# Single-head query copies, earlier weight loads and twenty constant products in a post-norm transformer block

## The chip, the cores and the metric

The kernel runs on the eight cores of one Trainium2 chip. Core 2b+h computes half h of batch row b; no core waits for another. The metric is the device time of one execution in microseconds, set by the slowest core.

## What is computed

Post-norm attention and a post-norm mixture of experts. The parts that matter:

```python
x = L0_attn_x   # (4, 1024, 256)
# attention, 16 heads of width 16, block-sparse mask (blocks of 128: own block, and global blocks)
scores = einsum('bhqd,bhkd->bhqk', q * scale, k) + mask
x = layernorm(x + softmax(scores) @ v @ w_out.T + b_out)
# 64 routed experts of hidden width 64, top 8 of a softmax router, and 2 shared ones of width 512
x = layernorm(x + sum_e gate_e * (silu(x @ w1_e + b1_e) @ w2_e + b2_e) + shared(x))
```

Each core has 512 queries and all 1024 keys of its batch row.

## The kernel before

One program in raw form: each engine has its own instruction stream, in an order written out by hand, and semaphores between them. Every product is made in 16-bit halves: a value is split into a high part (ScalarE) and a low part (the vector engine, `scalar_tensor_tensor`), and three products (high-high, high-low, low-high) are summed.

**Front.** SP loads weights and tokens in five DMAs (L359). ScalarE and the vector engine split them (`input_high` L452, `input_low` L618), eight steps, of which the last (`OUT_STEP`, the output weights) is made late. Bias rows and the small inputs (`rwraw`, `b2raw`, `bcol`) are loaded from ScalarE's queue (L472 to L475). POOL splits the bias rows in two pieces (`split_bias`, L400 to L404) and makes the identity (L419, L421). TensorE makes six projections (L898, each closed by a bias product, L914): keys and queries of two head groups. The results are evicted by `qk_high` (ScalarE) and `qk_low` (vector engine).

**Stacks.** A score product takes two heads at a time over 32-row places that hold high, high and low parts. So the evicted rows are copied within SBUF by DMA: keys into `ks` (`stack_keys`, L344), queries into `qz` (`stack_queries`, L353), in four groups (`STACK_GROUPS`): quad 0 first pair, quad 0 second pair, quad 1, quads 2 and 3. Each quad is four heads. In `qz` the other head's rows must be zero: the eviction makes the two copies, each masked by `hm` (L462, L629), and both are copied, zeros and all.

**Maxima, scores.** For each quad, 12 products (L983, L987) give row maxima, which the vector engine reduces (L655). `rows` transposes them (L995, L997), the vector engine makes their high and low parts (L663 to L669), and SP writes them as two rows into `qz` (L369, `qz<-mrl`). Only then may the quad's scores (L1030) start. TensorE's order is fixed: 24 maxima (`MAX_LEAD`: quads 0 and 1) and the first `rows` are placed ahead of the first scores, with half value projections (L889) between them. Then follow scores, exponentials (ScalarE L502), value sums (L1056), transposes back (L1004, L1122) and into features (L1013), the output projection, the first layer norm (`nmr` L741, then `y` on ScalarE L531), and 40 chunks of expert products with `up` and `down`, dense on TensorE to the end.

**Expert weights.** Ten groups of 1 MB. Two raw buffers `graw`; POOL loads (L396) and splits the first six groups, four pieces each: scale (L429), high (L432), low (L435, a subtraction of two SBUF tensors). The other four are split later by ScalarE and the vector engine. The loads of groups 0 and 1 stand in POOL's stream: the first after the first bias piece, the second after the key copies.

**Small lows.** After the last quad's row maxima, near 70 us, the vector engine makes the low parts of the output weights (L618), of the router weights (`rwl`, L634) and of the second bias (L636); then come the normalisation of quad 1 and the feature transposes that wait for it.

Of the kernel before, what the change touches and what calls it, by code (L numbers as in the profile page):

```python
# [6 lines left out]
NH, HD = 16, 16  # L7
# [4 lines left out]
def post_ln_block_kernel(  # L12
# [28 lines left out]
    ALU = mybir.AluOpType  # L41
# [110 lines left out]
    with ctx:  # L152
# [3 lines left out]
        def sem(name):  # L156
# [21 lines left out]
        hm = sb("hm", [128, 2])  # L178
# [19 lines left out]
        qmh, qml = (xkf.bitcast(f16)[:, 4 * Q * r:4 * Q * r + 4 * Q].rearrange("p (c e n) -> p c e n", c=2, e=2)  # L198
                    for r in range(2))
# [3 lines left out]
        b2h, b2l = (braw[:, 2 * Q + D // 2 * r:2 * Q + D // 2 * r + D // 2].bitcast(f16) for r in range(2))  # L203
# [8 lines left out]
        rwraw, b2raw = sb("rwraw", [128, KD, E])[:, :, :], sb("b2raw", [128, D])[:, :]  # L212
# [31 lines left out]
        s_hm = sem("head_masks_set")  # L244
# [5 lines left out]
        s_split = sem("ffn_weight_split_steps")  # L250
        s_late = [sem(f"last_ffn_weights_loaded{r}") for r in range(2)]
# [5 lines left out]
        STACK_LOADS = [6, 3, 3, 6]  # L257
        POOL_LOADS = [0, 3, 3, 0]
# [32 lines left out]
        SETUP_DVE = 5  # L291

        evicted = [sum(1 if p[0] else 2 for p in PROJECTIONS[:n + 1]) for n in range(len(PROJECTIONS))]
# [52 lines left out]
        def stack_queries(engine, group, signal):  # L346

            _, pairs = STACK_GROUPS[group]
            done = 3 * pairs[-1] + 2
            for part, places, ready in ((qmh, (0, 1), s_qkh), (qml, (2,), s_qkl)):  # L350
                engine.wait_ge(ready, evicted[done])
                for to, rows, quads, pair in stack_rows(group, places):
                    engine.dma_start(qz[to, quads, pair, :, :], part[rows, pair, :, :]).then_inc(signal, 16)  # L353
# [40 lines left out]
        def _(pool):  # L394
# [3 lines left out]
            def split_bias(cols, n):  # L398
# [12 lines left out]
            pool.wait_ge(s_pool, 1)  # L411
            pool.wait_ge(s_blo, 2 * 16)
# [4 lines left out]
            pool.wait_ge(s_pool, 2)  # L417
            split_bias(slice(B_OUT, BW), 1)
            pool.memset(ident[:, :], 0.0).then_inc(s_pool, 1)  # L419
            pool.wait_ge(s_pool, 3)  # L420
            pool.affine_select(out=ident[:, :], in_=ident[:, :], compare_op=ALU.not_equal, fill=1.0,  # L421
                               base=0, pattern=[[-1, 128]], channel_multiplier=1).then_inc(s_pool, 1)

            def split_group(g):
                src, high, low = graw[g % 2], gh[:, g, :], gl[:, g, :]
                done = 3 * NP * g
                pool.wait_ge(s_raw[g % 2], 16 * (g // 2 + 1))
# [12 lines left out]
            pool.wait_ge(s_pool, 4)  # L440
# [7 lines left out]
        def _(act):  # L448
# [5 lines left out]
            def qk_high(n):  # L454
                act.wait_ge(s_prj, n + 1)
                is_key, c, h = PROJECTIONS[n]
                if is_key:
                    act.activation(kh[:, c, X_HALF[h]], ps[:, n, :], ACT.Copy, scale=SQ / (SX * SW)).then_inc(s_qkh, 1)
                else:
                    act.wait_ge(s_hm, 8)  # L460
# [876 lines left out]
```

## Time and profile before

| | us |
|---|---|
| median of three runs | 220.59 (219.92 to 222.27) |
| the profiled execution | 218.38 |
| span of its slowest core (core 2) | 216.6 |
| span of the other seven | 204.1 to 209.2 |

The profiled core (core 2): TensorE busy 186.0 us (86%), vector engine 129.0, ScalarE 108.9, POOL 77.9. The chain that ended last is 75% TensorE, 11% DMA and 8% vector engine.

How to read it: the profile shows one core at a time, times from its span's start. A timeline row gives start, duration of the stretch, engine, line, operation, output and inputs, the number of instructions, and in brackets how long the engine was idle just before and what ended that. "SPq" and "ACTq" are DMA issues, with the time that the issue took. `xk` stands for the evicted queries too (they share its place), `braw` for the high parts of the second bias and of the row maxima, and `kl` for the normalised attention. The granted clock is TensorE's, as a share of 2.4 GHz: 0.50 is 1.2 GHz.

### The profile page before, as it was taken

The page shows a single profiled execution, that of the slowest core. Times are in us where ns is not written, and L with a number is a line of the kernel's source. Part 1 is how long each engine was busy: PE and PEld are TensorE (multiplying, and loading weights), DVE is VectorE, ACT ScalarE, POOL GpSimd, SP SyncE. Part 2 cuts the span into 40 slices and gives each one's busy share as a digit, 9 for nine tenths or more (in the row PEclk, how much of TensorE's full clock was granted, in tenths as well). Part 3 has the DMA queues.
Part 4 walks back from the last instruction along what each step waited for, and adds up shares of the span by engine and source line. Part 5 has one row for each costly group of instructions (what it writes and reads, how often), then busy time and mean ns, then how long its engine had stood idle before and what let it go on. Part 6 is the DMA issues. An engine that isn't in the chain of part 4 may idle for free.

```text
span 216.6 us, 4264 instructions; the slowest of 8 cores (204.1 to 216.6 us)
## 1 busy us (share of the span) xinstructions
PE 186.0 (86%) x1740; PEld 125.3 (58%) x1740; DVE 129.0 (60%) x254; ACT 108.9 (50%) x171; POOL 77.9 (36%) x100
## 2 busy tenths in 40 slices
PE   0399754939999469997999999999999999999990
PEld 0146533516665337585867666666666666666680
DVE  4486962947796950116475543669777844444474
ACT  0638110235767305246795745666668544444452
POOL 6299998989999999100000000000000000000000
PEclk9999996797999955599999999999999999999998
DMA  5926799952324050500000189992580800000002
GB/s 90 296 73 219 164 244 215 242 154 103 113 88 171 27 185 12 194 3 0 3 0 3 24 198 211 213 236 115 197 185 18 186 3 0 0 3 0 0 3 97
DMA packets 8155, 23.21 MB, mean 107 GB/s; under 512 B 1268, under 2 KB 2036, under 8 KB 6856
## 3 DMA queue, kind: packets, MB, share of 16 engines
q1 hardware_dynamic: 6304, 13.72, 26.9%
q0 software_dynamic: 1392, 8.98, 13.1%
q8 instruction: 14, 0.23, 0.5%
q10 hardware_dynamic: 440, 0.24, 0.4%
q14 instruction: 5, 0.04, 0.1%
HBM read 19.11 MB, written 0.66 MB: 91 GB/s over the span
## 4 chain that ended last, share of the span: by engine, by line
PE 75%; DMA 11%; DVE 8%; ACT 1%; SPq 1%; issue 1%; DVEq 0%; ACTq 0%
PE ps L889 50%; PE ps L1030 6%; PE ps L1056 5%; DMA qz<-xk 4%; PE ps L898 4%; DMA qz<-mrl 3%; DMA xk<-x_keys 3%; PE ps L983 2%; DVE rwl L634 2%; PE ps L1043 2%; DVE xk L629 1%; SPq L353 1%; PE ps L987 1%; PE ps L1195 1%; PE ps L1004 1%
## 5 line engine op out<-in xcount | busy, mean ns | idle before, releaser
L889 PE MATMUL ps<-gh,probs 128*128 128x256 f16 x320 | 54.3, 273 | 0.0
L889 PE MATMUL ps<-xh,gh 128*128 128x512 f16 (+1 forms) x172 | 47.8, 364 | 0.7 <-ACT xh L514 0.7
L545 ACT ACTIVATE wa<-ps,bcol 128x512 f32<-128x512 f32 x40 | 27.3, 686 | 34.5 <-PE ps L889 34.5
L889 PE MATMUL ps<-gl,probs 128*128 128x256 f16 x160 | 43.6, 273 | 0.0
L889 PEld LDWEIGHTS ps<-gh,probs 128*128 128x128 f16 x320 | 31.3, 98 | 11.3
L502 ACT ACTIVATE probs<-ps 128x1024 f32<-128x1024 f32 (+1 forms) x24 | 22.3, 952 | 25.5 <-PE ps L1043 14.2
L655 DVE TENSOR_REDUCE mx<-ps 128x2 f32<-128x512 f32 x32 | 20.4, 683 | 11.8 <-PE ps L983 11.7
L435 POOL TENSOR_TENSOR gl<-graw,gh 128x512 f16<-128x512 f32 x24 | 26.9, 1146 | 0.0
L889 PE MATMUL ps<-xh,gl 128*128 128x512 f16 (+1 forms) x86 | 24.3, 364 | 0.0
L889 PEld LDWEIGHTS ps<-xh,gh 128*128 128x128 f16 x172 | 16.6, 98 | 11.2 <-ACT xh L514 1.2
L775 DVE TENSOR_TENSOR probs<-xk,probs 128x512 f16<-128x512 f32 x32 | 21.9, 685 | 0.1
L556 ACT ACTIVATE probs<-xk 128x512 f16<-128x512 f32 x32 | 20.0, 624 | 2.8 <-DVE xk L770 2.8
L770 DVE TENSOR_TENSOR xk<-wa,qz 128x512 f32<-128x512 f32 x16 | 11.1, 692 | 14.4 <-ACT wa L545 14.4
L1030 PE MATMUL ps<-qz,ks 128*128 128x64 f16 (+2 forms) x176 | 16.4, 244 | 3.3 <-DMA qz<-mrl 3.3
L983 PE MATMUL ps<-ks,qz 128*128 128x256 f16 x64 | 12.4, 306 | 6.5 <-DMA qz<-xk 5.3
L889 PEld LDWEIGHTS ps<-gl,probs 128*128 128x128 f16 x160 | 15.7, 98 | 1.8
L432 POOL TENSOR_SCALAR gh<-graw 128x512 f16<-128x512 f32 x24 | 14.6, 629 | 0.0
L429 POOL TENSOR_SCALAR graw<-graw 128x512 f32<-128x512 f32 x24 | 14.1, 616 | 1.0 <-DMA graw<-w_ffn 0.9
L898 PE MATMUL ps<-xh,wah 128*128 128x512 f16 (+2 forms) x20 | 6.0, 345 | 9.0 <-ACT xh L452 9.0
L889 PEld LDWEIGHTS ps<-xh,gl 128*128 128x128 f16 x86 | 8.4, 98 | 8.9
L1030 PEld LDWEIGHTS ps<-qz,ks 128*128 128x128 f16 x176 | 10.2, 108 | 5.4 <-DMA qz<-mrl 3.5
L1056 PE MATMUL ps<-probs,vs 128*17 128x64 f32 (+2 forms) x352 | 13.3, 295 | 0.0
(155 smaller groups left out, 270.0 us busy)
## 6 DMA issues: line engine op xcount, KB each, us to landing
graw<-w_ffn POOLq DMA_DIRECT2D x8, 1024.0 KB, 5.2
qz<-gate_rows SPq DMA_DIRECT2D x8, 512.0 KB, 6.9
ks<-gate_rows SPq DMA_DIRECT2D x4, 512.0 KB, 15.1
graw<-w_ffn SPq DMA_DIRECT2D x2, 1024.0 KB, 5.5
xk<-x_keys SPq DMA_DIRECT2D x2, 512.0 KB, 8.1
qz<-xk SPq DMA_DIRECT2D x3, 256.0 KB, 10.2
wa<-w_attn SPq DMA_DIRECT2D x2, 256.0 KB, 6.7
wa<-w_attn SPq DMA_DIRECT2D x1, 512.0 KB, 10.2
```

What stands on the lines that cost most here:

```text
L432: pool.tensor_scalar(high[:, cols], src[:, cols], 1.0, 1.0, ALU.mult, ALU.mult).then_inc(s_split, 1)
L435: pool.tensor_tensor(low[:, cols], src[:, cols], high[:, cols], ALU.subtract).then_inc(s_split, 1)
L502: act.activation(probs[unit % 2][:, 2 * c:2 * c + 2, 0:w], ps[:, score_bank(n, 0):score_bank(n, 0) + 2, 0:w], ACT.Exp, scale=HD**-0.5 / SQ ...
L545: act.activation(hs[c % 4], ps[:, c % U_BANKS, :], ACT.Silu, bias=bcol[:, c:c + 1], scale=1.0 / (SX * SW)).then_inc(s_silu, 1)
L556: act.activation(hh[c % 4], hc[c % 4], ACT.Copy).then_inc(s_hh, 1)
L655: dve.reduce_max(dst, src, axis=AX.X).then_inc(s_free, 1)
L775: dve.tensor_tensor(hl[c % 4], hc[c % 4], hh[c % 4], ALU.subtract).then_inc(s_hl, 1)
L889: last = pe.matmul(dst, s, m, start=start and n == 0, stop=stop and n == len(terms) - 1, skip_group_check=skip)
L898: pe.matmul(ps[:, n, dst], (wah, wal)[a][:, k, col0:col0 + 128], (xh, xl)[b][:, k, tokens], start=start and k == 0 and a == b == 0, stop=F ...
L983: last = pe.matmul(ps[:, bank, 256 * (t % 2):256 * (t % 2) + 256], qz[:, q, c, e, TB * t:TB * t + TB], keys, start=True, stop=True)
L1030: last = pe.matmul(ps[:, score_bank(n, e), dst:dst + w], ks[:, q, c, TB * i:TB * i + TB], qz[:, q, c, e, src:src + w], start=q < NQ - 1 or ...
L1056: last = pe.matmul(ps[32 * g:32 * g + HD + 1, SUMS, dst:dst + w], vs[:, i, 4 * q + g, :], probs[unit % 2][:, g, src:src + w], start=u == 0 ...
```

## The change

The evicted queries are no longer masked: one eviction for both heads of a pair. The vector engine zeroes all of `qz` at its start, and `stack_queries` copies each head's 16 rows into its own half. The copies are spread over three queues. The loads of weight groups 0 and 1 go to SP, right behind the inputs; POOL's first own load is group 2, inside the split of group 1. POOL makes the identity before the bias pieces. The eighth input split and the small lows go ahead of the projections' evictions. TensorE multiplies the constant tile `ones` twenty times before its first projection. `b2h`, `b2l` get tiles of their own, and `rwraw`, `b2raw` lie in `probs`.

```diff
-        hm = sb("hm", [128, 2])
...
-        qmh, qml = (xkf.bitcast(f16)[:, 4 * Q * r:4 * Q * r + 4 * Q].rearrange("p (c e n) -> p c e n", c=2, e=2)
-                    for r in range(2))
+        qh, ql = (xkf.bitcast(f16)[:, 2 * Q * r:2 * Q * r + 2 * Q].rearrange("p (c n) -> p c n", c=2)
+                  for r in range(2))
...
-        STACK_LOADS = [6, 3, 3, 6]
-        POOL_LOADS = [0, 3, 3, 0]
+        STACK_LOADS = [6, 6, 6, 9]
+        POOL_LOADS = [3, 3, 3, 0]
...
+        WARM_UPS = 20
...
-        def stack_queries(engine, group, signal):
+        def stack_queries(engine, group, signal, heads=(0, 1)):
...
+                for e in heads:
+                    first = 64 * (q0 // 2) + 32 * e
+                    rows = slice(first, first + 32) if len(quads) == 2 else slice(first + q0 % 2, first + 32, 2)
+                    for r in places:
+                        to = slice(PAIR * r + HD * e, PAIR * r + HD * e + HD)
+                        engine.dma_start(qz[to, quad, pair, e, :], part[rows, pair, :]).then_inc(signal, 16)
...
@@ def _(sp): @@
+            for g in range(2):
+                sp.dma_start(graw[g][:, :], w_ffn[g, :, :]).then_inc(s_early[g], 16)
             stack_keys(sp, 0, s_stk[0])
-            for group in range(len(STACK_GROUPS)):
-                if group == len(STACK_GROUPS) - 1:
-                    stack_keys(sp, group, s_stk[group])
-                stack_queries(sp, group, s_stk[group])
+            sp.wait_ge(s_qzero, 1)
+            stack_queries(sp, 0, s_stk[0], (0,))
+            stack_queries(sp, 1, s_stk[1])
+            stack_keys(sp, 3, s_stk[3])
+            stack_queries(sp, 3, s_stk[3])
...
@@ def _(pool): @@
             split_bias(slice(0, B_OUT), 0)
-            load_group(0)
-            pool.memset(qz[KROWS:128, :, :, :, :].rearrange("p q c e n -> p (q c e n)").bitcast(f32), 0.0)\
-                .then_inc(s_pool, 1)
...
+                    if g == 1 and n == 0:
+                        load_group(2)
...
-                if g + 2 < NG:
+                if g >= 1:
                     load_group(g + 2)
...
+            pool.wait_ge(s_qzero, 1)
+            stack_queries(pool, 0, s_key[0], (1,))
             for group in range(1, len(STACK_GROUPS) - 1):
                 stack_keys(pool, group, s_key[group])
-            load_group(1)
...
@@ def _(act): @@
-            for step in range(VALUE_STEP + 1):
+            for step in range(OUT_STEP + 1):
                 input_high(step)
+            act.wait_ge(s_small, 3 * 16)
+            act.activation(rwh[:, :, :], rwraw, ACT.Copy, scale=SW).then_inc(s_smh, 1)
+            act.activation(b2h, b2raw, ACT.Copy, scale=SW).then_inc(s_smh, 1)
             for n in range(6):
                 qk_high(n)
-            for n in range(4):
+            values(0)
+            stack_queries(act, 2, s_stk[2])
+            for n in range(1, 4):
                 values(n)
...
@@ def _(dve): @@
-            for row in range(0, 128, 32):
-                for e in range(2):
-                    dve.memset(hm[row:row + 32, e:e + 1], SQ / (SX * SW) * (row // 32 % 2 == e)).then_inc(s_hm, 1)
...
+            dve.memset(qz[:, :, :, :, :].rearrange("p q c e n -> p (q c e n)").bitcast(f32), 0.0).then_inc(s_qzero, 1)
...
-            for step in range(VALUE_STEP + 1):
+            for step in range(OUT_STEP + 1):
                 input_low(step)
+            small_lows()
             for n in range(6):
                 qk_low(n)
...
-                    if q == NQ - 1:
-                        input_low(OUT_STEP)
-                        small_lows()
...
@@ def _(pe): @@
+            pe.wait_ge(s_init, 1)
+            for _ in range(WARM_UPS):
+                pe.matmul(ps[:, 7, :], ones[:, 0:128], ones[:, :], start=True, stop=True)
             pe.wait_ge(s_high, 2)
             projection(0, 0, ((0, 0),), True)
```

The key evictions are as before; `qk_high` and `qk_low` of a query now are one instruction each.

## Rows read from the trace of the kernel before

**Rows 1.** the spans of the cores: span in us, mean granted TensorE clock
```profile
core 2: 216.6 us, clock 0.933
...
core 5: 209.2 us, clock 0.971
```

**Rows 2.** timeline of core 0: start, us, engine, line, operation
```profile
22.32 0.60 PE L983 MATMUL ps<-ks,qz 128*128 128x256 f16 x4 [0.95 <-POOL ident L421]
...
28.29 2.48 DVE L655 TENSOR_REDUCE mx<-ps 128x2 f32<-128x512 f32 x4 [2.06 <-PE ps L983]
...
44.96 1.03 PE L1030 MATMUL ps<-qz,ks 128*128 128x512 f16 x2 [6.86 <-DMA qz<-mrl]
```

**Rows 3.** DMA issues (core 2): count, KB each, median us to landing
```profile
graw<-w_ffn POOLq DMA_DIRECT2D x8, 1024.0 KB, 5.2
...
qz<-xk SPq DMA_DIRECT2D x3, 256.0 KB, 10.2
...
qz<-xk SPq DMA_DIRECT2D x6, 64.0 KB, 2.1
...
bcol<-hidden_bias ACTq DMA_DIRECT2D x1, 20.0 KB, 8.9
```

**Rows 4.** timeline of core 5, 26 to 50 us
```profile
27.23 0.60 PE L983 MATMUL ps<-ks,qz 128*128 128x256 f16 x4 [2.62 <-issue]
...
49.58 1.03 PE L1030 MATMUL ps<-qz,ks 128*128 128x512 f16 x2 [5.71 <-DMA qz<-mrl]
```

**Rows 5.** timeline of core 2, 71 to 78 us
```profile
71.57 5.16 DVE L634 SCALAR_TENSOR_TENSOR rwl<-rwraw,rwh 128x128 f16<-128x128 f32 x1
...
72.09 4.48 POOL L435 TENSOR_TENSOR gl<-graw,gh 128x512 f16<-128x512 f32 x4
...
77.84 1.09 PE L1013 MATMUL ps<-ident,kl 128*128 128x128 f32 x4 [5.05 <-DVE kl L683]
```

**Rows 6.** timeline of core 0, 72 to 85 us
```profile
72.58 0.63 PE L1013 MATMUL ps<-ident,kl 128*128 128x128 f32 x4 [1.02 <-DVE kl L683]
...
84.15 0.66 PE L1122 MATMUL ps<-ident,braw 128*128 128x128 f32 x4
```

**Rows 7.** the chain that ended last (core 2): start, us, what
```profile
95.78 0.59 PE ps L1122 x4
```

**Rows 8.** core 2 by stage: busy by engine (instructions), clock, DMA share, GB/s
```profile
80.00:90.00 10.00, 10.00 (x107) 6.13 (x106) 0.38 (x1) 4.69 (x5) 7.20 (x9) 0.50 0.30 105
```

**Rows 9.** timeline of core 0, 11 to 26 us
```profile
11.59 0.63 ACT L452 ACTIVATE wah<-wa 128x512 f16<-128x512 f32 x1 [0.69 <-DMA wa<-w_attn]
...
14.82 3.51 POOL L415 MEMSET qz<- 32x4096 f32 x1
...
18.54 1.41 DVE L629 SCALAR_TENSOR_TENSOR xk<-ps,hm,xk 128x512 f16<-128x512 f32 x2 [0.86 <-ACT xk L462]
...
18.85 6.46 SPq L353 DMA_DIRECT2D qz<-xk  x9
```

**Rows 10.** timeline of core 0, TensorE's first products
```profile
8.48 1.13 PE L898 MATMUL ps<-xh,wah 128*128 128x512 f16 x2 [8.48 <-ACT xh L452]
...
9.40 1.06 PE L898 MATMUL ps<-xh,wal 128*128 128x512 f16 x2
```

**Rows 11.** timeline of core 5, first layer norm
```profile
87.69 4.49 POOL L435 TENSOR_TENSOR gl<-graw,gh 128x512 f16<-128x512 f32 x4
...
93.03 0.16 DVE L741 SCALAR_TENSOR_TENSOR nmr<-mv,rstd 128x1 f32<-128x1 f32 x1
```

**Rows 12.** timeline of core 0, first layer norm
```profile
84.11 4.49 POOL L435 TENSOR_TENSOR gl<-graw,gh 128x512 f16<-128x512 f32 x4
...
88.83 0.16 DVE L741 SCALAR_TENSOR_TENSOR nmr<-mv,rstd 128x1 f32<-128x1 f32 x1
```

**Rows 13.** timeline of core 5, POOL's first weight splits
```profile
30.25 2.36 POOL L429 TENSOR_SCALAR graw<-graw 128x512 f32<-128x512 f32 x4
...
42.08 2.35 POOL L429 TENSOR_SCALAR graw<-graw 128x512 f32<-128x512 f32 x4 [1.81 <-DMA graw<-w_ffn]
```

More of the change, by code:

```diff
@@ L197, in post_ln_block_kernel @@
         xkf, waf = (w[:, :, :].rearrange("p k n -> p (k n)") for w in (xk, wa))
-        qmh, qml = (xkf.bitcast(f16)[:, 4 * Q * r:4 * Q * r + 4 * Q].rearrange("p (c e n) -> p c e n", c=2, e=2)
-                    for r in range(2))
+        qh, ql = (xkf.bitcast(f16)[:, 2 * Q * r:2 * Q * r + 2 * Q].rearrange("p (c n) -> p c n", c=2)
+                  for r in range(2))
         hc = [xkf[:, Q * r:Q * r + Q] for r in range(4)]
         hs = [waf[:, Q * r:Q * r + Q] for r in range(4)]
-        b2h, b2l = (braw[:, 2 * Q + D // 2 * r:2 * Q + D // 2 * r + D // 2].bitcast(f16) for r in range(2))
+        b2h, b2l = (sb(f"b2_{part}", [128, D], f16)[:, :] for part in ("high", "low"))
         mrh = braw[0:16, 2 * Q + D:2 * Q + D + TB // 2].bitcast(f16)
@@ L250, in post_ln_block_kernel @@
         s_split = sem("ffn_weight_split_steps")
+        s_early = [sem(f"first_ffn_weights_loaded{r}") for r in range(2)]
         s_late = [sem(f"last_ffn_weights_loaded{r}") for r in range(2)]
@@ L291, in post_ln_block_kernel @@
         SETUP_DVE = 5
-        evicted = [sum(1 if p[0] else 2 for p in PROJECTIONS[:n + 1]) for n in range(len(PROJECTIONS))]
+        WARM_UPS = 20
+        evicted = [n + 1 for n in range(len(PROJECTIONS))]
         block = ctx.enter_context(nc.Block())
@@ L344, in stack_keys @@
                     engine.dma_start(ks[to, quads, pair, :], part[rows, pair, :]).then_inc(signal, 16)
-        def stack_queries(engine, group, signal):
-            _, pairs = STACK_GROUPS[group]
+        def stack_queries(engine, group, signal, heads=(0, 1)):
+            quads, pairs = STACK_GROUPS[group]
+            q0, c0 = quads[0], pairs[0]
+            quad = slice(q0, q0 + 2) if len(quads) == 2 else q0
+            pair = slice(c0, c0 + 2) if len(pairs) == 2 else c0
             done = 3 * pairs[-1] + 2
-            for part, places, ready in ((qmh, (0, 1), s_qkh), (qml, (2,), s_qkl)):
+            for part, places, ready in ((qh, (0, 1), s_qkh), (ql, (2,), s_qkl)):
                 engine.wait_ge(ready, evicted[done])
-                for to, rows, quads, pair in stack_rows(group, places):
-                    engine.dma_start(qz[to, quads, pair, :, :], part[rows, pair, :, :]).then_inc(signal, 16)
+                for e in heads:
[4 more added lines that the diff above has]
+                        engine.dma_start(qz[to, quad, pair, e, :], part[rows, pair, :]).then_inc(signal, 16)
         @block.sync
@@ L456, in qk_high @@
                 is_key, c, h = PROJECTIONS[n]
[L457 to L460, printed above, removed]
[L461 to L462 removed]
+                dst = kh[:, c, X_HALF[h]] if is_key else qh[:, c, :]
+                act.activation(dst, ps[:, n, :], ACT.Copy, scale=SQ / (SX * SW)).then_inc(s_qkh, 1)
             def values(n):
@@ L604, in _ @@
             dve.memset(ones_out[:, :], SC).then_inc(s_init, 1)
-            for row in range(0, 128, 32):
-                for e in range(2):
-                    dve.memset(hm[row:row + 32, e:e + 1], SQ / (SX * SW) * (row // 32 % 2 == e)).then_inc(s_hm, 1)
             dve.memset(gx[:, :, :, :], -3.0e38).then_inc(s_gx, 1)
@@ L621, in qk_low @@
                 is_key, c, h = PROJECTIONS[n]
[L622 to L630 removed]
+                high, low = (w[:, c, X_HALF[h]] if is_key else w[:, c, :] for w in ((kh, kl) if is_key else (qh, ql)))
+                dve.wait_ge(s_qkh, n + 1)
+                dve.scalar_tensor_tensor(low, ps[:, n, :], SQ / (SX * SW), high, ALU.mult, ALU.subtract)\
+                    .then_inc(s_qkl, 1)
             def small_lows():
```

47 lines of the change are left out of this document (18 added, 29 removed).

## The prediction

> **What bounds the kernel now.** I read the spans of the eight cores first, because the metric is the slowest of them. The profiled execution took 218.38 us, its slowest core 216.6, so 1.8 us lie around the span; the median of the three runs is 220.59, and all runs lie between 219.92 and 222.27. Core 2 is slowest, core 5 follows at 209.2 [rows 1], and the other six end earlier. So there are two questions: what makes core 2 an outlier, and what all cores share.
>
> The timeline of core 0 shows what they share [rows 2]. The first of the 24 maxima products that are placed ahead of the scores starts at 22.32. The vector engine then reduces one maximum after another, with one hole of 2.06 us in which the next copies have not landed, and TensorE has nothing left at 38.10. It waits 6.86 us, to 44.96, for the two rows of row maxima (`qz<-mrl`). They leave SP's queue behind the stack copies of the last two quads, and the page's list of DMA issues shows why that is long: the large query copies land 10.2 us after issue, the small early ones after 2.1 [rows 3]. Core 5 shows the same picture later: 27.23, ready at 43.87, waiting 5.71 to 49.58 [rows 4].
>
> The timeline of core 2 around 70 us shows the outlier [rows 5]. The small low part of the router weights (`rwl`, L634), in which both tensors read are in SBUF, lasts 5.16 us, over the whole run of four subtractions on POOL (L435, 4.48 us, also reading SBUF). The next feature transposes wait 5.05 us on TensorE for what follows on the vector engine. In core 0 the same wait is 1.02 us [rows 6]. From these transposes to the last back-transposes core 2 needs 95.78 - 77.84 = 17.94 us [rows 5, 7], core 0 only 84.15 - 72.58 = 11.57 [rows 6], and the table by stage says why: core 2's granted clock is 0.50 there, the 1.2 GHz level [rows 8]. So core 2 lost 4.0 us to the stall and 6.4 to the clock; without both it would end at 206.2, below core 5.
>
> **The change part by part.** The deciding core is then core 5, from 209.2.
>
> *Weights of groups 0 and 1 behind the inputs, on SP.* In core 0 the last input has landed by 11.59 [rows 9]. One megabyte takes 5.2 us from issue to landing alone [rows 3], so two in a row end at about 11.6 + 2 x 5.2 = 22 at worst, and at about 19 if the two overlap. The copies of group 0 queue behind them. They are issued only as the evictions finish (the first queries at 18.85 [rows 9]) and have landed by 22.32 today [rows 2]. So the first maxima move by 0 to +2 us here, and in core 5, whose inputs come later, by 0 to +4 with the same sum. What it buys is that the two megabytes no longer fall between 14 and 32, where the stack copies are.
>
> *Single heads' queries.* The two masked evictions per query tile become one: the vector pair that took 1.41 us [rows 9] becomes about 0.7, twice, and as much on ScalarE. The query copies carry half the bytes (the zeros stay in place) in twice as many DMAs: 24 instead of 12, of which SP issues 15, POOL 3 and ACT 6. SP's keys and queries are 21 DMAs instead of 18. Nine query issues took it 6.46 us [rows 9], 0.72 each, so core 0's SP ends near 18 + 21 x 0.72 = 33 to 34, about as today (half as many rows in each DMA should make it less; I leave that out). ScalarE's six hold it some 4 us between its first two value evictions; the values are needed only when the scores begin, ten us later, which covers it; uncovered they would delay the scores by those 4 us. POOL's three hold back its keys and splits by about 2. The zeroing goes to the vector engine: POOL's 4096-column memset took 3.51 us [rows 9]. The first real product comes at 8.48 and needs ScalarE alone [rows 10]; the vector engine's setup is short, so the wait for the inputs covers the memset; uncovered it would cost 3.5. On POOL that memset, and both weight loads ahead of the splits, go.
>
> *Small lows and the output weights' low part early.* Three vector instructions leave the place near 70 us (1.02 us of TensorE's wait in core 0, 5.05 in core 2) and go between the input lows and the query evictions, where POOL's bias subtraction can hold them, with the query evictions queued behind. ScalarE makes their high parts there too and first waits for the small loads, the last of which lands 8.9 us after its issue [rows 3], near 14 if issued near 5; the key evictions wait behind it. Together I cost this at 0 to +2 us. The saved eviction time (1.4 us) pays for that, so I take zero for the start of the maxima, with -2 and +4 as bounds. The 1.0 us is gained later.
>
> *Twenty constant products.* Two of the first products take 9.40 - 8.48 = 0.92 us, 0.46 each [rows 10], the 1.2 GHz level. Twenty take between 9.2 us and half of that. They start when the vector engine has set `ones`, its second instruction; were that at 3 us, they would end between 7.6 and 12.2. The real products start at 8.48 in core 0 [rows 10]. That saves up to 2 us of slow products or delays them by up to 3.7; but the bias pieces and the low parts, which come from POOL and the vector engine, are then late next. I take zero.
>
> *The wait for the row maxima.* Core 0's 24 maxima without their hole need 38.10 - 22.32 - 2.06 = 13.7 us [rows 2]. In core 5 this gives 27.2 + 13.7 = 40.9 for the first scores, instead of 49.58: -8.7. With the wait alone gone it is -5.7. The row copies have to land by then too: in core 0, SP's last issue near 34 and 2.1 us of landing give 36, and 22.3 + 13.7 is 36.0, so there is no reserve. I take -8.5. With the 1.0 us, core 5 stands at 209.2 - 9.5 = 199.7.
>
> **What is late next.** In the first layer norm `nmr` (L741) is again a vector instruction of the same kind with both tensors in SBUF. In core 5 it runs at 93.03, and POOL's last run of four subtractions spans 87.69 to 92.18 [rows 11]; in core 0 it is 88.83 against 84.11 to 88.60 [rows 12]. So today it comes just after, by 0.8 and 0.2 us. The change moves it by 9.5, to 83.5. POOL moves less: core 5's splits begin at 30.25 and lose 1.81 to a late load [rows 13]. That wait goes, and the start comes up to 3 us earlier, since the loads and the memset ahead of it are gone but three query copies come in. I take -4, bounds -1.8 and -5. The last subtractions then span 83.7 to 88.2, and `nmr` falls at their start. Held to their end like `rwl`, it comes at about 88.4, and core 5's gain shrinks to 4.6: 204.6. The stall is bounded by 0 and 4.5 us; the trace has one full example and I take it, as `rwl` is the nearest row. With 1.8 around the span: 206.4 us.
>
> **Rivals.**
> (a) The stall does not come, because `nmr` slips ahead of the run, or POOL is faster: 199.7 + 1.8 = 201.5; an earlier start of the maxima takes up to 2 off. For it: both shifts are only known to some 2 us, and the run covers under half of POOL's period. Against: eight cores, and one hit suffices. Or `nmr` gets in after the first of the four subtractions, 4.49 / 4 = 1.1 us [rows 11]: 202.6. Against that: `rwl` did not get in between the four [rows 5].
> By the Trainium skill's page "SBUF — State Buffer", section "Who interferes with whom", a vector instruction with two SBUF inputs is held for one whole GpSimd instruction that reads SBUF. By that rule it is the 202.6; the trace agrees that it is held, and has it held for four.
> (b) The stall comes and TensorE's clock falls as it did in core 2: up to 6.4 on top, 206.4 to 212.8. For it: core 2's own case [rows 5, 8]. Against: in today's layer norm TensorE waits too, for `nmr` among others, and the one full loss of clock in the rows followed 5.05 us of waiting, longer than this stall.
> (c) The weights hold the copies, or many small copies hold the row maxima: the wait moves and most of the gain is given back. Each us by which the first maxima slip beyond +4 costs one: at 8 to 12 us, 213 to 220.
> (d) Slower than before: the same place, but the weights and inputs share the memory of all eight cores, and core 5's two megabytes, issued behind late inputs, land so late that its maxima start beyond 27.2 + (216.6 - 199.7) = 44 us. That is the point at which it decides; 47 would give 224.5 with the stall not reached. Nothing in the rows is so slow.
> (e) The warm-up does not do what it says: the clock falls again before the inputs arrive. That costs nothing against today, since the products start slow today.
>
> **How the numbers follow.** Stall without clock loss (203 to 210): 0.42, the forecast, 206.4. No stall 0.17, or a stall of one subtraction 0.08 (together 198 to 203). Stall with clock loss (210 to 214): 0.13. Gain mostly given back (214 to 222.8): 0.13. Slower: 0.07. The range 199 to 214 leaves out about 0.2. About 1% is what a measurement of this kernel can tell from no change, that is 218.4 to 222.8. Faster: 0.42 + 0.17 + 0.08 + 0.13 + 0.05 of the part up to 218.4 = 0.85; same 0.08; slower 0.07.
>
> **What would show it.** The first `qz<-mrl` wait under 2 us and the first scores near 37 (core 0) to 41 (core 5) show the main step. No `rwl` near 70 us, and no low clock after it, show the second. `nmr` lasting several us beside L435 shows the stall; 0.16 us refutes it. First maxima after 30 in most cores would make the forecast wrong, as would first products still at 0.43 us if they then set the evictions.

## The result, and the profile after

The changed kernel takes 205.76 us in the median of four executions (205.21 to 207.51), the kernel before 220.25 beside it (219.56 to 222.27): a ratio of 0.934, interval 0.926 to 0.943. The forecast was 206.4 in a range of 199 to 214. The profiled execution took 205.21, its slowest core 203.4. Left out below are executions in which cores of one die ran at a much lower clock throughout, and such cores of a profile, since that happens to any of these kernels; it left a single execution of three of the runs.

The spans of the cores after (span in us, mean granted clock) answer to [rows 1]. The outlier is gone, and core 3 is slowest instead of core 2:

```profile
core 3: 203.4 us, clock 0.982
...
core 5: 200.6 us, clock 0.998
```

The timeline of core 5 answers to [rows 4] and [rows 11]:

```profile
23.94 0.60 PE L987 MATMUL ps<-ks,qz 128*128 128x256 f16 x4 [2.98 <-DMA qz<-xk]
...
29.90 0.61 PE L987 MATMUL ps<-ks,qz 128*128 128x256 f16 x4 [1.90 <-DMA qz<-xk]
...
40.07 0.60 PE L1034 MATMUL ps<-qz,ks 128*128 128x512 f16 x2
...
78.70 4.50 POOL L448 TENSOR_TENSOR gl<-graw,gh 128x512 f16<-128x512 f32 x4
...
84.29 0.16 DVE L742 SCALAR_TENSOR_TENSOR nmr<-mv,rstd 128x1 f32<-128x1 f32 x1
```

The first scores come at 40.07 instead of 49.58, with no wait for the row maxima, and none is left ahead of the first scores of any core. `nmr` runs 1.1 us behind POOL's subtractions and is not held. In core 3 it is. The chain that ended last there (start, us, what) names the two places where time was given back, a small load and the stall. Below it stands POOL's run of subtractions, from the timeline of the same core:

```profile
6.46 12.76 DMA bcol<-hidden_bias
...
26.32 1.01 PE ps L987 x4
...
82.22 3.99 DVE nmr L742
```

```profile
81.70 4.48 POOL L448 TENSOR_TENSOR gl<-graw,gh 128x512 f16<-128x512 f32 x4
```

The page's list of DMA issues, of the same core, answers to [rows 3]:

```profile
graw<-w_ffn SPq DMA_DIRECT2D x4, 1024.0 KB, 10.9
...
qz<-xk SPq DMA_DIRECT2D x6, 64.0 KB, 4.8
...
bcol<-hidden_bias ACTq DMA_DIRECT2D x1, 20.0 KB, 12.8
```

`hidden_bias` lands 12.8 us after its issue, beside megabytes on SP that now take 10.9, and core 3's first maximum comes at 26.32. Over the eight cores `hidden_bias` took 6.3 to 9.3 us before and takes 11.1 to 14.7 now. `nmr` takes 3.98 us, to the end of POOL's run of four (81.70 to 86.18). Cores 2 and 7 hold theirs 2.77 and 2.80 us, the other five 0.16 to 0.65.

The timeline of core 0 answers to [rows 2] and [rows 10]:

```profile
9.21 0.59 PE L899 MATMUL ps<-xh,wah 128*128 128x512 f16 x2
9.64 0.59 PE L899 MATMUL ps<-xh,wal 128*128 128x512 f16 x2
...
19.26 0.31 ACT L489 ACTIVATE rwh<-probs 128x128 f16<-128x128 f32 x1 [3.59 <-DMA bcol<-hidden_bias]
...
26.86 1.01 PE L987 MATMUL ps<-ks,qz 128*128 128x256 f16 x4 [6.23 <-DMA qz<-xk]
...
46.13 0.81 SPq L381 DMA_DIRECT2D qz<-mrl  x1
46.14 0.58 POOL L408 DMA_DIRECT2D graw<-w_ffn  x1 [0.30 <-POOL gl L448]
...
52.07 0.61 PE L1034 MATMUL ps<-qz,ks 128*128 128x512 f16 x2 [1.21 <-DMA qz<-mrl]
```

The first products now take 0.22 us each instead of 0.46. The evictions, which stand behind `rwh` on ScalarE, start at 19.78, and the first maximum comes 4.5 us later than before (22.32). The last three lines show a wait that I had not foreseen: the row copy of quad 1, 4 KB, lands about 6 us after its issue beside a load of 1 MB, and the scores wait. Quad 2 repeats it (0.98).

One number per core sorts the rest: the time from the first maximum to the end. It was 182.7 in core 0 (205.0 less 22.3), 182.0 in core 5 and 193.5 in core 2; it is now 175.3, 176.7 and 177.2.

What lies ahead of that depends on when the inputs arrive, which differs from core to core and from execution to execution: ScalarE's first high part of the tokens (`xh`) starts between 7.2 and 10.8 us in the profiles of this document. Counted from there, and as means over the eight cores, the first maximum came after 15.2 us and comes after 17.2 now; from it to the first scores it was 22.4 us and is 15.7. So the front has become 2.0 us longer, and the way to the scores 6.7 shorter. From `xh` to the end it was 198.6 us and is 193.5.

### The profile page after: what moved, and what is told of

Read it like the earlier page. It is cut to its first block, busy times and chain, and to the rows that moved or that the text cites. A ratio compares the mean times of both kernels' runs of the same rounds, so it can differ in the third digit from the quotient of the medians.

```text
span 203.4 us, 4308 instructions; the slowest of 8 cores (199.0 to 203.4 us)
## 1 busy us (share of the span) xinstructions
PE 183.7 (90%) x1760; PEld 122.0 (60%) x1760; DVE 128.6 (63%) x245; ACT 106.7 (52%) x169; POOL 74.7 (37%) x100
## 3 DMA queue, kind: packets, MB, share of 16 engines
q0 software_dynamic: 1200, 6.93, 10.1%
## 4 chain that ended last, share of the span: by engine, by line
PE 74%; DVE 12%; DMA 7%; ACT 2%; ACTq 2%; issue 1%; DVEq 0%
PE ps L890 54%; DMA bcol<-hidden_bias 6%; PE ps L1060 5%; DVE mx L660 5%; PE ps L1034 4%; PE ps L987 2%; DVE nmr L742 2%; PE ps L1047 2%; DVE gx L660 1%; PE ps L991 1%; DVE kl L633 1%; DMA qz<-xk 1%; PE ps L1008 1%; PE ps L1200 1%; ACTq L484 1%
## 5 line engine op out<-in xcount | busy, mean ns | idle before, releaser
L890 PE MATMUL ps<-xh,gh 128*128 128x512 f16 (+1 forms) x172 | 48.3, 368 | 0.7 <-ACT xh L524 0.7
L512 ACT ACTIVATE probs<-ps 128x1024 f32<-128x1024 f32 (+1 forms) x24 | 22.3, 953 | 11.5 <-PE ps L1034 8.1
L890 PE MATMUL ps<-xh,gl 128*128 128x512 f16 (+1 forms) x86 | 24.8, 371 | 0.0
L771 DVE TENSOR_TENSOR xk<-wa,qz 128x512 f32<-128x512 f32 x16 | 11.1, 691 | 14.4 <-ACT wa L555 14.4
L890 PEld LDWEIGHTS ps<-gl,probs 128*128 128x128 f16 x160 | 15.7, 98 | 1.8
L443 POOL TENSOR_SCALAR gh<-graw 128x512 f16<-128x512 f32 x24 | 14.1, 609 | 0.0
L1034 PE MATMUL ps<-qz,ks 128*128 128x64 f16 (+2 forms) x176 | 13.5, 220 | 0.0
L771 DVE TENSOR_TENSOR xk<-wa,ps 128x512 f32<-128x512 f32 x8 | 5.5, 689 | 11.9 <-PE ps L1200 11.9
L1060 PE MATMUL ps<-probs,vs 128*17 128x64 f32 (+2 forms) x352 | 11.8, 274 | 0.0
L785 DVE SCALAR_TENSOR_TENSOR gl<-graw,gh 128x512 f16<-128x512 f32 x16 | 11.0, 685 | 0.0
## 6 DMA issues: line engine op xcount, KB each, us to landing
graw<-w_ffn SPq DMA_DIRECT2D x4, 1024.0 KB, 10.9
```

The source lines that it names most:

```text
L512: act.activation(probs[unit % 2][:, 2 * c:2 * c + 2, 0:w], ps[:, score_bank(n, 0):score_bank(n, 0) + 2, 0:w], ACT.Exp, scale=HD**-0.5 / SQ ...
L771: dve.tensor_tensor(hc[c % 4], hs[c % 4], gates, ALU.mult).then_inc(s_hc, 1)
L890: last = pe.matmul(dst, s, m, start=start and n == 0, stop=stop and n == len(terms) - 1, skip_group_check=skip)
L1034: last = pe.matmul(ps[:, score_bank(n, e), dst:dst + w], ks[:, q, c, TB * i:TB * i + TB], qz[:, q, c, e, src:src + w], start=q < NQ - 1 or ...
L1060: last = pe.matmul(ps[32 * g:32 * g + HD + 1, SUMS, dst:dst + w], vs[:, i, 4 * q + g, :], probs[unit % 2][:, g, src:src + w], start=u == 0 ...
```

## The experiments

All are edits of the changed kernel, some shown in outline. Each was timed beside the kernel before, but not in the session in which the changed kernel was, so a difference of some 2 us between two of them is read from the profiles too.

### nmr without its second tensor

```diff
-dve.scalar_tensor_tensor(nmr[:, t:t + 1], mv[:, t, 0:1], -1.0, rstd[:, t:t + 1], ALU.mult, ALU.mult)
+dve.tensor_scalar(nmr[:, t:t + 1], mv[:, t, 0:1], rstd[:, t:t + 1], -1.0, ALU.mult, ALU.mult)
```

> The first layer norm's shift (nmr) is made by tensor_scalar, with the reciprocal deviation as a column operand, so that it reads one SBUF tensor instead of two; nothing else differs from the changed kernel. Theory (nmr is held for POOL's run of four subtractions because it reads two SBUF tensors): nmr takes about 0.16 to 0.2 us in every core, cores 2, 3 and 7 lose their 2.8 to 4.0 us, the slowest span falls from 203.4 to the 202.2 that core 0 shows today, where the row copies wait, and the time falls by about 1 us, to 204.5. Rival (any vector instruction is held there): nmr or the one behind it still lasts 3 to 4 us and the time stays at 205.8.

204.09 us in the median of three executions (203.54 to 204.63). Timeline of core 2, where `nmr` falls into POOL's run:

```profile
79.67 4.49 POOL L448 TENSOR_TENSOR gl<-graw,gh 128x512 f16<-128x512 f32 x4
82.57 0.21 DVE L742 TENSOR_SCALAR nmr<-mv,rstd 128x1 f32<-128x1 f32 x1
```

With a column as scalar operand it takes 0.21 us in all eight cores, in the middle of POOL's run too. So the hold came with the second tensor operand. It was worth 1.7 us (205.76 less 204.09), less than one hold: core 0, which was held for 0.37 us only, stood at 202.2 already.

### Without the constant products

```diff
-WARM_UPS = 20
+WARM_UPS = 0
```

> No constant products ahead of the projections (0 instead of 20). Theory (the front is set by bias pieces, small loads and copies): the first real products take 0.43 to 0.46 us each again, but the evictions start where they did, and the time is 205.8 within 0.5. Rival (the constant products carry part of the gain): the projections end 1 to 2 us later, the first maxima too, and the time is 207 to 208.

207.99 us (207.21 to 208.51), ratio to before 0.950 [0.943, 0.957]: 2.2 us more than the changed kernel in the median, though the times of the two overlap (207.51 there). Timeline of core 6:

```profile
8.57 1.04 PE L899 MATMUL ps<-xh,wah 128*128 128x512 f16 x2 [8.57 <-ACT xh L466]
9.40 1.06 PE L899 MATMUL ps<-xh,wal 128*128 128x512 f16 x2
```

Two products take 0.83 us again, twice the 0.43 behind the constant products. The granted clock reads 1.00 here, as it does in the kernel before, so it is these durations alone that show the half speed which the prediction called the 1.2 GHz level.

The first maxima come at 27.6 on average over the cores instead of 25.1, but about half of that is not the edit's: `xh` starts at 9.1 on average in this execution, at 7.8 in that of the changed kernel. From `xh` to the first bias product it is 7.3 us here and 6.8 after the change, so up to there the products gain 0.5 us: they double the speed, but the real ones also start behind them. In four cores the rows of quad 0 are then issued 0.1 to 1.5 us behind a POOL load, and the first scores wait 1.8 to 2.6 us. From `xh` to the end it is 1.1 us more than after the change. So of the 2.2 us about one is shown; the rest may be late inputs.

### Small loads behind the evictions

```diff
+for n in range(6):
+    qk_high(n)
 act.wait_ge(s_small, 3 * 16)
 act.activation(rwh[:, :, :], rwraw, ...)
 act.activation(b2h, b2raw, ...)
-for n in range(6):
-    qk_high(n)
...
-small_lows()
 for n in range(6):
     qk_low(n)
+small_lows()
```

> The waits for the small loads, the high parts of router weights and second bias, and their low parts stand behind the six evictions instead of ahead of them. Theory (the evictions wait 4 to 5 us for the last small load, bcol, which now shares the DMA engines with 2 MB of weights): key evictions begin near 15 to 16 instead of 19.8, the first maxima at 22 to 23 instead of 24.5 to 26.3, later stages 2 to 3 us earlier; POOL's splits, which start with the evictions too, follow, so the time falls by about 2 us, to 204. Rival (the copies then wait for the 2 MB ahead of them in SP's queue): evictions are earlier but the first maxima are not, and the time stays at 205.8.

204.82 us in a single execution, inconclusive as a time. Timeline of core 0:

```profile
16.26 0.60 ACT L472 ACTIVATE kh<-ps 128x512 f16<-128x512 f32 x1 [1.75 <-PE ps L915]
...
24.31 0.82 PE L987 MATMUL ps<-ks,qz 128*128 128x256 f16 x4 [2.18 <-DMA qz<-xk]
...
32.31 1.04 PE L987 MATMUL ps<-ks,qz 128*128 128x256 f16 x4 [2.86 <-DMA qz<-xk]
```

The wait for `hidden_bias` did hold the evictions: they start at 16.26 instead of 19.78, and the first maximum 2.5 us earlier. But SP still issues its copies one after another (nine in 7.13 us from 19.68), and the second group's maxima wait 2.86 us where they waited for nothing. The means over the cores say the same: from `xh` to the first maximum it is 1.4 us less than after the change (15.9), from there to the first scores 1.3 more (17.0).

### Two edits: nmr, and the row copies ahead of POOL's loads

```diff
 if g >= 1:
+    if g <= 2:
+        pool.wait_ge(s_row[g], 2 * 16)
     load_group(g + 2)
```

and the nmr edit.

> nmr as a column operation, and in addition POOL waits, ahead of its loads of groups 3 and 4, until the row-maxima copies of quads 1 and 2 have landed. Theory (these copies of 4 KB wait 5 to 6 us where a 1 MB load was issued just before them, in cores 0, 4, 5 and 6): qz<-mrl lands in about 2 us in every core, no wait for it is left on TensorE, the spans come down to 197 to 199.5 in all cores, and the time to about 201.5. Rival (the copies are slow for another reason, or POOL's later splits hold the end): the waits of 1 to 2 us ahead of the scores of quads 1 and 2 stay and the time is that of nmr_column, 204.5.

200.90 us in a single execution. Timeline of core 0:

```profile
26.45 1.01 PE L989 MATMUL ps<-ks,qz 128*128 128x256 f16 x4 [5.63 <-DMA qz<-xk]
...
45.39 0.59 SPq L381 DMA_DIRECT2D qz<-mrl  x1
47.65 0.58 POOL L408 DMA_DIRECT2D graw<-w_ffn  x1 [2.23 <-DMA qz<-mrl]
```

The row copy has landed 2.3 us after its issue, and in this execution no core waits for one. `nmr` takes 0.21 us in all eight. From the first maximum to the end every core takes 172.3 to 173.1 us: the two losses behind the first maximum are gone, and only its start still differs.

> The kernel with two edits once more (nmr with the column as a scalar operand, POOL's loads of groups 3 and 4 held until the row copies have landed), for an interval. Theory: both waits are gone in every core, so the time is what the start of the maxima leaves, plus 173 us from the first maximum to the end in each core (172.5 in core 0 of its first profile: 198.9 less 26.4); a core whose inputs come 3 us later than the others' sets the time, so 200 to 204, median near 202. Rival: the 200.9 of the one earlier run was luck, one of the two edits does nothing, and the median is 204 to 205, that of the kernel with the nmr edit alone.

Five executions, 201.20 to 203.49. With the one above, the median of six is 202.8, 1.5% below the changed kernel's, and no time of the one reaches the other's: this version is the faster one, by little. Timeline of core 6, which shows what the two edits leave open:

```profile
37.71 1.24 SPq L381 DMA_DIRECT2D qz<-mrl  x1
37.80 0.62 POOL L408 DMA_DIRECT2D graw<-w_ffn  x1
...
44.52 1.03 PE L1036 MATMUL ps<-qz,ks 128*128 128x512 f16 x2 [3.12 <-DMA qz<-mrl]
```

Quad 0's row copy is issued together with POOL's load of group 2, which the edit does not hold back, and the first scores wait 3.12 us. This core takes 177.8 us from its first maximum to the end; the five others take 172.3 to 173.4.

### Only the row copies ahead of POOL's loads

> The changed kernel with one edit: POOL waits for the two row copies of quads 1 and 2 before it issues the loads of weight groups 3 and 4; nmr stays as it is. Theory: a row copy of 4 KB is late (5 to 6.5 us instead of about 2) because a load of 1 MB was issued just ahead of it; so all waits for qz<-mrl behind the first scores go below 0.3 us, and first score to last score takes 33.2 us in every core, as in the kernel with both edits, where cores 0, 4, 5 and 6 of the changed kernel took 35.5 to 36.3. But POOL is then a little later against the layer norm, and nmr is held in several cores by 1 to 4 us: 203 to 206. Rival: row copies are late for another reason (the row's path on the vector engine); the waits stay at 1 to 2 us and the time stays at 205 to 207.

208.28 us in a single execution. In five more, the slowest of the cores that remain ended at 206.4 to 208.7, against 203.4 to 205.7 in the four executions of the changed kernel. So it is slower than the changed kernel, and slower than expected. The profile is of one of the five; timeline of core 2, and its table by stage (busy of TensorE, weight loads, vector engine, ScalarE and POOL; granted clock, DMA share, GB/s):

```profile
83.72 4.75 DVE L744 SCALAR_TENSOR_TENSOR nmr<-mv,rstd 128x1 f32<-128x1 f32 x1
83.97 4.47 POOL L448 TENSOR_TENSOR gl<-graw,gh 128x512 f16<-128x512 f32 x4
```

```profile
85.00:90.00 5.00, 0.88 (x4) 0.71 (x4) 4.81 (x6) 0.56 (x1) 4.06 (x5) 0.86 0.00 0
90.00:95.00 5.00, 4.31 (x22) 3.16 (x21) 1.38 (x4) 1.78 (x4) 0.00 (x0) 0.50 0.63 210
```

The rows are on time as before, but now POOL's loads follow the rows, so its runs keep step with the vector engine, and `nmr` meets them: 2.60 to 4.75 us in cores 0 to 3. Held 4.75, core 2 needs 181.7 us from its first maximum, 9.0 more than the 172.7 of core 2 with both edits. 2.1 of these lie ahead of its first scores (17.3 us from the first maximum, against 15.2) and have nothing to do with `nmr`. 4.5 are the hold. Beside the remaining 2.4 stands the clock, which falls to the 1.2 GHz level behind TensorE's wait (0.88 us busy in five). Held 2.60, core 1 needs 176.1, 3.3 more than with both edits: 2.4 are the hold.

### POOL's subtractions one at a time

The kernel with the rows first, and POOL makes scale, high and low of one piece before the next:

```diff
-for cols in W_PIECES: scale
-for n, cols in enumerate(W_PIECES): high
-for n, cols in enumerate(W_PIECES): low
+for n, cols in enumerate(W_PIECES): scale, high, low
```

> The kernel with the row copies ahead of POOL's loads (nmr unchanged; there nmr lasted 2.6 to 5.1 us in the six undisturbed cores), with one more edit: POOL makes scale, high and low of one piece after another, so that its subtractions no longer stand four in a row (4.5 us) but one at a time (1.15 us) between operations with one SBUF input. Theory: a vector instruction with two SBUF inputs is held until POOL's uninterrupted stretch of two-input subtractions ends; then nmr lasts at most 1.3 us in every core, and the time is 201 to 204. Rival: it is held for as long as POOL has anything queued, or for a fixed number of instructions whatever they are; then nmr still lasts 2 to 5 us in some cores and the time stays near 206 to 208.

Four executions, 203.92 to 206.64 us, median 205.2. Timeline of core 0:

```profile
85.50 1.15 POOL L446 TENSOR_TENSOR gl<-graw,gh 128x512 f16<-128x512 f32 x1
85.57 1.10 DVE L742 SCALAR_TENSOR_TENSOR nmr<-mv,rstd 128x1 f32<-128x1 f32 x1
86.63 0.61 POOL L440 TENSOR_SCALAR graw<-graw 128x512 f32<-128x512 f32 x1
```

No `nmr` lasts over 1.10 us, and this one ends with the subtraction. So the hold is as long as POOL's unbroken row of two-tensor operations. It is the kind of operation that counts, not the row alone: where `nmr` falls into a row of POOL's high parts, which read one tensor and take 0.6 us each, it ends with the single one that it met. Core 3 with only the row copies ahead of the loads:

```profile
81.34 2.35 POOL L443 TENSOR_SCALAR gh<-graw 128x512 f16<-128x512 f32 x4
82.83 0.33 DVE L744 SCALAR_TENSOR_TENSOR nmr<-mv,rstd 128x1 f32<-128x1 f32 x1
```

The median stays above the 201 to 204 expected. In six cores the first scores wait 1.2 to 1.8 us for quad 0's row copies here, so the time does not price this cure against the column operand, which took 0.21 us in the middle of a row and is the simpler one.

### Weight groups 0 and 1 back on POOL

```diff
-for g in range(2):
-    sp.dma_start(graw[g][:, :], w_ffn[g, :, :]).then_inc(s_early[g], 16)
...
 split_bias(slice(0, B_OUT), 0)
+load_group(0)
...
     stack_keys(pool, group, s_key[group])
+load_group(1)
```

The load of group 2 goes back behind the split of group 0 with it.

> The changed kernel with one part undone: the loads of weight groups 0 and 1 go back from SP, behind the inputs, to POOL's stream. Theory: these two megabytes are what makes the small loads late (hidden_bias 12.8 us to landing against 8.9 before), and through them the evictions of cores 0 and 3. Then hidden_bias lands in about 9 us, the evictions of cores 0 and 3 start by 17 instead of 19.8, and the first maxima of these cores come near 24 instead of 26.3 and 26.9; POOL's splits start 2 to 4 us later than now, so that the run of four subtractions meets nmr in other cores; the time is 204 to 207. Rival 1: the small loads are late for another reason, hidden_bias still takes over 12 us, and the time is 206 to 209, because only POOL is later. Rival 2: the weights fall among the stack copies again, the wait for the row maxima ahead of the first scores comes back with over 3 us, and the time is 209 to 214.

207.97 us (207.18 to 209.21), ratio to before 0.941 [0.931, 0.951]. DMA issues of core 7, and its timeline:

```profile
qz<-xk SPq DMA_DIRECT2D x6, 64.0 KB, 8.3
...
bcol<-hidden_bias ACTq DMA_DIRECT2D x1, 20.0 KB, 6.7
```

```profile
35.63 1.03 PE L980 MATMUL ps<-ks,qz 128*128 128x256 f16 x4 [7.04 <-DMA qz<-xk]
```

`hidden_bias` is fast again (6.7 to 8.5 us over the cores), the 64 KB copies take 8.3 us (4.8 in core 3 after the change), and every core's second group waits 1.6 to 7.0 us. So the two megabytes behind the inputs did delay the small loads, and their place there is still worth about 2 us: 2.2 in the median, and 2.1 from `xh` to the end, in the mean over the cores.

### Masked queries back

```diff
-act.activation(dst, ps[:, n, :], ACT.Copy, scale=SQ / (SX * SW))
+for e in range(2):
+    act.activation(qmh[:, c, e, :], ps[:, n, :], ACT.Copy, scale=hm[:, e:e + 1])
...
-STACK_LOADS, POOL_LOADS = [6, 6, 6, 9], [3, 3, 3, 0]
+STACK_LOADS, POOL_LOADS = [6, 3, 3, 6], [0, 3, 3, 0]
```

The vector engine's low parts go the same way, and all query copies of group 0 go to SP again.

> The changed kernel with one part undone: the queries are evicted twice, masked, and copied with their zeros (32 rows in each copy instead of 16, half as many copies); early weights, early lows and constant products stay. Theory: the smaller copies are what took the wait for the row maxima away, so it comes back: first scores near 44 to 47 in most cores with 3 to 6 us of waiting, and the time is 209 to 213. Rival: the early weights took it away, since no megabyte falls among the copies any more; the wait stays under 1 us, the first maxima slip by the 1.4 us of the masked evictions, and the time is 206 to 208.

208.63 us in the median of three executions (207.87 to 208.69), ratio 0.942 [0.927, 0.957]. The large copies take 11.1 us again in core 1, whose first scores come at 45.19:

```profile
45.19 1.03 PE L1040 MATMUL ps<-qz,ks 128*128 128x512 f16 x2 [3.33 <-DMA qz<-mrl]
```

Four cores wait 2.5 to 3.3 us there, four under 0.6. The smaller copies carry 2.9 us in the median and 1.3 from `xh` to the end, in the mean over the cores. The wait of 5.7 to 6.9 in [rows 2, 4] comes back neither with the large copies alone nor with the megabytes alone (at most 2.23 with the weight groups on POOL); that it needs both is the likely reading, but no run undoes the two together.

### Small lows back behind the maxima

```diff
-for step in range(OUT_STEP + 1):
+for step in range(VALUE_STEP + 1):
     input_low(step)
-small_lows()
...
 max_rows(q, r)
+if q == NQ - 1:
+    input_low(OUT_STEP)
+    small_lows()
```

(and the same for their high parts on ScalarE; `b2h`, `b2l`, `rwraw` and `b2raw` lie where they lay before)

> The changed kernel with one part undone: the output weights' split and the small lows go back behind the last quad's row maxima, and with them ScalarE's wait for the small loads. Theory: their early place costs the front, 3 to 4 us in the cores whose small loads come late, so the evictions start near 16 in all cores and the first maxima near 23.5 to 24.5; behind the maxima, near 60 us, rwl can be held over a POOL run (up to 4.5 us) and the place costs 1 us at least: 204 to 208, with the slowest core one in which rwl is held. Rival: the late place costs nothing, since the vector engine has time there; no rwl is over 0.5 us and the time is 202 to 204. Second rival: the front gains nothing, because the copies of the second group cannot follow (a second wait of 2 to 4 us inside the maxima), and the late place costs its 1 us: 206 to 208.

213.51, 214.30 and 214.97 us: the largest loss of all. Timeline of core 3:

```profile
68.09 5.16 DVE L639 SCALAR_TENSOR_TENSOR rwl<-rwraw,rwh 128x128 f16<-128x128 f32 x1
68.61 4.48 POOL L447 TENSOR_TENSOR gl<-graw,gh 128x512 f16<-128x512 f32 x4
```

Core 2's misfortune of [rows 5] is back, in cores 3 and 4 of this execution (in core 4 it hits the output weights' low part, 5.22 us): they end at 209.6 and 211.7 with the clock at 0.50 from 75 to 80, the others at 198.4 to 203.0. By the spans it changes core from execution to execution. Of 43 more of the kernel before, 41 took 215.4 us or longer; the two others, 210.15 and 210.74, are the only ones in which every core ended before 209.

### All three edits

The two edits, and the small loads behind the evictions.

> The changed kernel with three edits: nmr with the column as a scalar operand, POOL's loads of groups 3 and 4 held until the row copies have landed, and the small loads' splits behind the evictions instead of ahead of them. Theory: the three losses seen after the change add up; nmr is 0.21 us, no wait for qz<-mrl is over 0.5 us, the first maxima come near 23.5 to 24.5 in cores with early inputs, and the time is 198 to 200. Rival: the earlier evictions are given back in the wait for the second group's copies, which SP issues one after another; then it is that of the kernel with two edits, 200 to 202, with waits of 2 to 4 us on qz<-xk inside the maxima.

204.97 us in the median of four executions (204.22 to 208.05): slower than with two edits. Timeline of core 0:

```profile
23.33 0.60 PE L989 MATMUL ps<-ks,qz 128*128 128x256 f16 x4 [2.51 <-DMA qz<-xk]
...
30.16 0.61 PE L989 MATMUL ps<-ks,qz 128*128 128x256 f16 x4 [2.76 <-DMA qz<-xk]
...
36.66 0.62 POOL L408 DMA_DIRECT2D graw<-w_ffn  x1
36.72 1.11 SPq L381 DMA_DIRECT2D qz<-mrl  x1
...
42.40 0.82 PE L1036 MATMUL ps<-qz,ks 128*128 128x512 f16 x2 [2.01 <-DMA qz<-mrl]
```

The maxima start 3.1 us earlier than with two edits, and the first scores 0.9 us later (41.54 there). 2.76 go to the second group. The rest goes to quad 0's row copies: with earlier maxima POOL's load of group 2, which the edit does not hold back, is issued just ahead of them, and they land 5.7 us after issue.

### All three edits, and the load of group 2 held back too

```diff
 if g == 1 and n == 0:
+    pool.wait_ge(s_row[0], 2 * 16)
     load_group(2)
```

> The kernel with all three edits, and POOL also waits for quad 0's row copies before it issues the load of weight group 2. Theory: with earlier maxima this load falls just ahead of quad 0's row copies (36.66 against 36.72 in core 0 with three edits), so these land 5.7 us after issue and the first scores wait 1.0 to 2.0 us in five cores; with the load behind them no first score waits over 0.3 us, and the first scores come 15 to 18 us after the first maximum: 200.5 to 203, about that of the kernel with two edits, as the second group's wait of 1.4 to 2.8 us stays. Rival: the rows are late because of the stack copies of the last quads on the same queue; the waits of 1 to 2 us stay, and the time is 204 to 206.

Four executions, 200.77 to 205.34, median 203.3. Timeline of core 0:

```profile
22.82 0.60 PE L990 MATMUL ps<-ks,qz 128*128 128x256 f16 x4 [2.41 <-DMA qz<-xk]
...
30.14 0.61 PE L990 MATMUL ps<-ks,qz 128*128 128x256 f16 x4 [2.02 <-DMA qz<-xk]
...
37.59 0.59 SPq L381 DMA_DIRECT2D qz<-mrl  x1
39.62 0.62 POOL L408 DMA_DIRECT2D graw<-w_ffn  x1 [2.79 <-DMA qz<-mrl]
41.20 0.60 PE L1037 MATMUL ps<-qz,ks 128*128 128x512 f16 x2
```

The rows land within 2.0 us, and no core waits for them. The start that is 3.6 us earlier than with two edits brings 0.3 us at the first scores (41.20 against 41.54), and the time is the same within what these runs can tell. The means over the cores agree: 1.4 us less from `xh` to the first maximum than with two edits, 1.5 more from there to the first scores. So in the changed kernel ScalarE's wait for `hidden_bias` costs almost nothing that the stack copies would not take anyway.

## Why the prediction was right or wrong

**The wait for the row maxima** went, as said. That core 5's first scores, put at 40.9, came at 40.07 is luck, though: its first maximum was 3.3 us earlier and the path from there 2.4 us longer than the 13.7 taken; 1.90 of these are the wait for the second group. No core had a path of 13.7; the shortest, without a wait, is 14.9 (core 3).

**The outlier** was read right: core 2's small lows were held, and the late place alone costs 8 to 9 us (lows late). The 7.4 us that separate core 2 from core 5, the next (216.6 to 209.2), are half of the gain of 14.5.

**The stall at `nmr`** came, for whole runs, but not in core 5, on which the sum was made. POOL there moved from 87.69 to 78.70, 9.0 earlier instead of the 4 taken and beyond the bound of 5, and as far as `nmr` itself (93.03 to 84.29, 8.7). The stall hit cores 2, 3 and 7. "One hit suffices" was the part of the argument that held, and it cost less than the 4.9 us of the sum (199.7 to 204.6): 1.7, by the run that takes it away. In core 3 TensorE's clock fell too, for a few products only; its table by stage, in the order of the one above, has 0.70 from 85 to 90, and 0.96 in the 5 us behind it.

```profile
85.00:90.00 5.00, 2.46 (x11) 1.70 (x12) 3.75 (x10) 1.91 (x4) 1.79 (x3) 0.70 0.36 93
```

**Weights behind the inputs and small lows early** were mis-sized. Priced apart at 0 to +2 us each (the first +4 in core 5), and taken as zero together with bounds of -2 and +4, they meet: the megabytes delay the small loads, and ScalarE waits for these ahead of the evictions. Counted from `xh`, the first maxima came 2.0 us later on average. They moved by +4.5 in core 0, beyond the bounds, and by +2.8 in core 3; core 5's moved by -3.3, since its inputs came 3.6 us earlier in this execution. Of core 0's 4.5, the run with the small loads behind the evictions shows 2.5.

**Twenty constant products** were taken as zero because the bias pieces and low parts would be late next. Without them the median is 2.2 us longer, of which the profiles show about one. In core 0 TensorE's 20 products ran from 2.87 to about 9.2, and the real ones began behind them without a wait, at 0.22 us each. In cores 1, 4 and 5 they held the real ones back to 10.1, 1.7 to 2.1 us, the delay that the prediction had allowed for.

**A term was missing**: the row copies of quads 1 and 2. Core 5, without a stall, should have ended at 199.7 and ended at 200.6; its row copies cost 2.9 us (waits of 0.77 and 2.11). So that 205.76 agrees with 206.4 to 0.6 us is luck in good part, with errors of both signs in it: the constant products, core 5's early inputs and its missing stall on one side, the small loads and the row copies on the other. The sum was made on core 5; core 3 decided.

**The rivals.** (a) did not come about: three cores were held for longer than one subtraction. (b) came in part: core 3's clock fell, for less than the 6.4 us. (c) and (d) did not. (e) fell: two real products took 0.43 us at once.

By the Trainium skill's page "SBUF — State Buffer", section "Who interferes with whom", the hold is one whole GpSimd instruction. The run with single subtractions agrees (1.10 us against 1.15), and so do the rows of high parts (0.33 us). Where four subtractions follow each other, the traces show 4.75 and 5.16 us, and the measurement decides.

## What to carry to other kernels

In these traces a vector instruction that reads two SBUF tensors was held to the end of the unbroken row of POOL's two-tensor operations that it met. On a critical path, take the small tensor as a scalar column or use it elsewhere, before tuning anything that shifts the two engines against each other, since a fix elsewhere (the rows first) can bring them into step and lose more than it gains. Edits that are harmless alone can meet at one wait, so price the small loads behind whatever is moved ahead of them. An earlier start is worth only what the next queue can follow. And before a difference of 2 us is credited to an edit, count from the arrival of the inputs.

## What the hardware showed that I had not expected

A 4 KB copy within SBUF on SP's queue landed 2.3 us after issue when POOL's load of 1 MB came behind it (two edits), and 5 to 6 us when the load came first or with it (core 0 after the change). Over the changed kernel's cores, every row copy of quads 1 and 2 that made scores wait was issued within 1.9 us behind such a load or together with it; five issued so did not, nor did those issued over a microsecond ahead of one.

The Trainium skill's page "DMA: Bandwidth & Descriptors", section "Queues, rings and completion order", says that a DMA's semaphore write lands only after every earlier write of the same DMA engine, across its queues. That agrees with the order of issue deciding here; no run separates it from plain sharing of the engines.
